# A fused attention and expert-mixture block: row maxima shared out anew, the preparation reordered, the residual added by TensorE

## The diff under test

Three things are changed. First, the maxima of all four groups are shared out in one list over the slots of the mixture and of the first three attention groups, with a "room" for every slot; slots that also normalise or turn back an output get less. Second, the preparation handles the first half of the tokens up to V before the second half's transposes; VectorE normalises the second half after the first half's low parts, and the filler products of TensorE are moved. Third, at the end TensorE adds tiles 4 to 7 of the residual by products with the unit matrix into the output banks, tiles 6 and 7 have a bank each, the last cast is cut in two, VectorE copies instead of adding, and ScalarE copies tile 6.

```diff
-MAX_COST = [64 + len(u[5]) * u[3] for u in MAXU]
-MIX_MAX = [range(0)] * MIX_FIRST + spread(MAX_COST, [1] * (len(MIXU) - TAIL - MIX_FIRST))
-ATT_SLOTS = [u[3] + 128 for u in ATTU]
-ATT_MAX = spread(MAX_COST, ATT_SLOTS[-TAIL:] + ATT_SLOTS[:-TAIL])
+def max_cost(unit):
+    qt, k0, wc, w, piece, heads = unit
+    return len(heads) * (w + (112 if k0 + w == (qt + 1) * P else 64))
+def room(g, i):
+    if g < 0:
+        return 4200 if i >= MIX_FIRST else 0
+    if g == G - 2 and i >= NATT - TAIL or g > G - 2:
+        return 0
+    n = g * NATT + i
+    other = 1600 if n >= 2 and (n - 2) % NATT in HALF_ENDS else 1000 if n >= 4 and (n - 4) % NATT in HALF_ENDS else 0
+    return max(6 * ATTU[i][3] + 420 - other, 0)
+def shares():
+    out = spread([max_cost(u) for u in MAXU] * G,
+                 [room(-1, i) for i in range(len(MIXU))] + [room(g, i) for g in range(G - 1) for i in range(NATT)])
...
-        OUTB = [bank[i] for i in (0, 1, 7, 0)]
+        OUTB = [bank[i] for i in (0, 1, 7)]
+        def out_tile(tt):
+            return bank[tt - 6][:, 0:C] if tt >= 6 else OUTB[tt // 2][:, tt % 2 * C:(tt % 2 + 1) * C]
...
-        PREP = [("x", c, hf) for hf in range(2) for c in range(CC)] + [("v", t) for t in range(TT)] \
+        PREP = [u for hf in range(2) for u in [("x", c, hf) for c in range(CC)] + [("v", 4 * hf + t) for t in range(4)]] \
...
+        LOW_ORDER = sorted((u for u in PREP if u[0] != "cw"), key=lambda u: u[0] != "x")
...
-            act.wait_ge(out_done, 5)
+            act.wait_ge(proj_mm, 4)
+            nc.scalar.activation(xs[:, 6, :], out_tile(6), ACT.Copy).then_inc(out_six, 1)
+            act.wait_ge(out_six, 1)
             act.dma_start(out[:, 6:7, :], xs[:, 6:7, :]).then_inc(out_in, 16)
...
-            weigh()
             chain(measure(3))
             gather(1)
-            deviations(1)
-            norm(range(TT // 2, TT))
+            weigh()
...
+                if u == ("x", CC - 1, 0):
+                    deviations(1)
+                    norm(range(TT // 2, TT))
...
-                    nc.vector.tensor_copy(o_s[m // 2][:, cols], onrm[b][:, :]).then_inc(last_done, 1)
+                    if m == 2 * G - 2:
+                        nc.vector.tensor_copy(o_s[m // 2][:, cols], onrm[b][:, :]).then_inc(last_done, 1)
+                    else:
+                        for part in (slice(0, HALF // 2), slice(HALF // 2, HALF)):
+                            nc.vector.tensor_copy(o_s[m // 2][:, HALF + part.start:HALF + part.stop],
+                                                  onrm[b][:, part]).then_inc(last_done, 1)
...
-            for tt in range(4, TT):
-                add_tile(tt)
+            dve.wait_ge(proj_mm, 3)
+            nc.vector.tensor_copy(xs[:, 4:6, :].rearrange("p t c -> p (t c)"), OUTB[2][:, :]).then_inc(out_done, 1)
+            dve.wait_ge(proj_mm, 5)
+            nc.vector.tensor_copy(xs[:, 7, :], out_tile(7)).then_inc(out_done, 1)
...
                 if u == ("x", CC - 1, 0):
-                    keep_warm(6)
+                    keep_warm(12)
                 if i == LAST_X:
-                    keep_warm(3)
+                    pe.wait_ge(prep_lo, lows(i - 7))
+                    pe.wait_ge(prep_hi, i - 6)
+                    keep_warm(3, bank[(i + 1) % 8])
...
                 if b == 3 and groups[0] == 0:
-                    pe.wait_ge(out_done, 1)
+                    pe.wait_ge(out_done, 2)
...
             values(G - 1, NATT - 1)
+            pe.wait_ge(mix_added, 4)
+            for tt in range(4, TT):
+                nc.tensor.matmul(out_tile(tt), identf[:, :], xs[:, tt, :], start=False, stop=False, skip_group_check=True)
             still = identf[:, :].bitcast(BF16)
-            for _ in range(22):
+            for _ in range(10):
```

More of the change, by code:

```diff
@@ L138, in thirds, with share, joins @@
     return [items[n * k // 3:n * (k + 1) // 3] for k in range(3)]
-MAX_COST = [64 + len(u[5]) * u[3] for u in MAXU]
 MIX_FIRST = 3
 TAIL = 3
-MIX_MAX = [range(0)] * MIX_FIRST + spread(MAX_COST, [1] * (len(MIXU) - TAIL - MIX_FIRST))
-ATT_SLOTS = [u[3] + 128 for u in ATTU]
-ATT_MAX = spread(MAX_COST, ATT_SLOTS[-TAIL:] + ATT_SLOTS[:-TAIL])
-def slot_maxima(g, i):
[L153 to L158, removed]
+def max_cost(unit):
[12 more added lines that the diff above has]
+                 [room(-1, i) for i in range(len(MIXU))] + [room(g, i) for g in range(G - 1) for i in range(NATT)])
+    for s in range(len(out) - 1):
+        edge = out[s].start // len(MAXU) * len(MAXU) + len(MAXU)
+        if out[s].stop > edge:
+            out[s], out[s + 1] = range(out[s].start, edge), range(edge, out[s + 1].stop)
+    return out
+SHARES = shares()
+def share(g, i):
+    s = i if g < 0 else len(MIXU) + g * NATT + i
+    return SHARES[s] if 0 <= s < len(SHARES) else range(0)
+def slot_maxima(g, i):
+    return [divmod(k, len(MAXU)) for k in share(g, i)]
+def joins(g, i):
+    k = share(g, i)
+    return k.stop // len(MAXU) - 1 if len(k) and k.stop % len(MAXU) == 0 else None
 def turns(g, i):
-    return g + 1 < G and i == (NATT if g >= 0 else len(MIXU)) - TAIL - 1
-IN_MIXTURE = NMAX + ATT_MAX[TAIL - 1].stop
+    if g < 0:
+        return joins(g, i - 1)
+    return joins(g, i - 1) if i else joins(-1, len(MIXU) - 1) if g == 0 else joins(g - 1, NATT - 1)
+IN_MIXTURE = share(-1, len(MIXU) - 1).stop + sum(turns(-1, f) is not None for f in range(len(MIXU)))
 def max_banks():
@@ L288, in block_kernel @@
         proj_mm, out_done, out_in = sem("proj_mm"), sem("out_done"), sem("out_in")
-        PREP = [("x", c, hf) for hf in range(2) for c in range(CC)] + [("v", t) for t in range(TT)] \
+        out_six = sem("out_six")
+        PREP = [u for hf in range(2) for u in [("x", c, hf) for c in range(CC)] + [("v", 4 * hf + t) for t in range(4)]] \
             + [("qk", b, hf) for b in (0, 1, 2) for hf in range(2)] + [("cw", hf) for hf in range(2)] \
@@ L297, in block_kernel @@
         ROUTE_AT = [unit[("qk", 0, 0)], unit[("qk", 0, 1)], unit[("qk", 1, 0)]]
+        LOW_ORDER = sorted((u for u in PREP if u[0] != "cw"), key=lambda u: u[0] != "x")
         def lows(i):
-            return sum(u[0] != "cw" for u in PREP[:i + 1])
+            return LOW_ORDER.index(PREP[i]) + 1
         block = ctx.enter_context(nc.Block())
@@ L399, in _ @@
             for i in range(3):
-                sp.wait_ge(out_done, i + 1 + i // 2)
+                sp.wait_ge(out_done, i + 1)
                 sp.dma_start(out[:, 2 * i:2 * i + 2, :], xs[:, 2 * i:2 * i + 2, :]).then_inc(out_in, 16)
-            sp.wait_ge(out_done, 6)
+            sp.wait_ge(out_done, 4)
             sp.dma_start(out[:, 7:8, :], xs[:, 7:8, :]).then_inc(out_in, 16)
@@ L554, in _ @@
             nc.scalar.activation(wT[0][:, :, 2 * C:], wvr_raw[:, :, :], ACT.Copy).then_inc(wv_hi, 1)
-            act.wait_ge(var_done, 2)
-            nc.scalar.activation(root[:, 4:8], veps[:, 4:8], ACT.Sqrt).then_inc(root_done, 1)
             def split_expert(e):
@@ L573, in _ @@
                     nc.scalar.activation(rroot[:, :], rveps[:, :], ACT.Sqrt).then_inc(rroot_done, 1)
-                if u in (("v", 0), ("v", 3)):
-                    c = u[1] // 3
+                if u in (("v", 4), ("v", 6)):
+                    c = u[1] // 2 - 2
                     act.wait_ge(weff_done, c + 1)
@@ L591, in _ @@
                     ins.then_inc(prep_hi, 1)
+                if u == ("x", CC - 1, 0):
+                    act.wait_ge(var_done, 2)
+                    nc.scalar.activation(root[:, 4:8], veps[:, 4:8], ACT.Sqrt).then_inc(root_done, 1)
                 if u in FIRST_SPLITS:
@@ L760, in _ @@
             norm(range(TT // 2))
-            weigh()
             chain(measure(3))
             gather(1)
-            deviations(1)
-            norm(range(TT // 2, TT))
-            for i, u in enumerate(PREP):
+            weigh()
+            for u in LOW_ORDER:
+                i = unit[u]
                 b = bank[i % 8]
-                if u[0] == "cw":
-                    continue
                 if u == ("x", 0, 1):
@@ L863, in _ @@
                 mix_gate(f)
-                if f and turns(-1, f - 1):
-                    split_max(0)
+                if turns(-1, f) is not None:
+                    split_max(turns(-1, f))
                 for gi in parts[0]:
@@ L876, in _ @@
                     row_max(*gi)
-                if turns(-1, f):
-                    join_max(0)
+                if joins(-1, f) is not None:
+                    join_max(joins(-1, f))
             def add_mixture(b):
@@ L946, in add_out @@
                 nc.vector.tensor_tensor(r, r, OUTB[b][:, :], ALU.add).then_inc(out_done, 1)
[L948 to L952, removed]
             for g in range(G):
@@ L957, in _ @@
                     n = g * NATT + i
-                    if i and turns(g, i - 1):
-                        split_max(g + 1)
+                    if turns(g, i) is not None:
+                        split_max(turns(g, i))
```

(36 more changed lines are left out.)

## The program it belongs to

```python
xn = _layernorm(x, axis=-1)
# attention: 16 heads of 16 channels, 8 of them "low"; weights scaled per head
fused = jnp.einsum('btc,fc->btf', x, W_attn)          # x is xn here
Qf = jnp.concatenate([ws * Q_std, Qf_low], axis=-1)
Kf = jnp.concatenate([ws * K_std, Kf_low], axis=-1)
out = _causal_attention(Qf, Kf, V)
out = out.transpose(0, 2, 1, 3).reshape(B, T, C)
attn = jnp.einsum('btc,oc->bto', out, W_proj)
# mixture: 8 experts of width 128, the two best per token
probs = softmax(router_in @ router_w.T); topw, topi = top_k(probs, 2)
a = silu(einsum('td,edf->tef', flat, gate_w)) * einsum('td,edf->tef', flat, up_w)
y = einsum('ted,te->td', einsum('tef,efd->ted', a, down_w), cw) * SCALE
return x + attn + y
```

## Where the time went without the edit

| | before |
|---|---|
| time, median of 3 | 253.9 us |
| the profiled execution's own time | 253.56 us |
| its span | 251.8 us |
| TensorE busy | 234.6 us (93%) |
| VectorE busy | 174.9 us (69%) |
| ScalarE busy | 117.4 us (47%) |
| GpSimd busy | 122.7 us (49%) |
| chain that ended last, by engine | PE 40%, DVE 18%, POOL 16%, DMA 7% |

### Its profile

The page is one execution under the profiler, slowest core; times in us unless marked ns, Lnnn a source line. Parts: engine busy times, 40 slices in busy tenths (PEclk is TensorE's granted clock), DMA queues, the critical chain, the costliest instruction groups (busy, mean ns, idle before and its releaser), DMA issues.

```text
span 251.8 us, 4029 instructions
## 1 busy us (share of the span) xinstructions
PE 234.6 (93%) x1359; PEld 157.1 (62%) x1359; DVE 174.9 (69%) x515; ACT 117.4 (47%) x239; POOL 122.7 (49%) x173
## 2 busy tenths in 40 slices
PE   7769999989899999999899999999999999999981
PEld 2359876778787878788755555545554453666541
DVE  2995764467777686887679998899988995116033
ACT  2147853320202213000366757567675678785830
POOL 8268972967686984844332600546005370263100
PEclk9979999999999999999999999999999999999997
DMA  6922049969750499510000002950000000001102
GB/s 202 405 85 105 3 78 231 268 134 129 129 168 1 95 146 138 124 47 0 3 1 0 0 8 27 150 82 1 7 3 0 0 3 7 0 3 49 35 3 85
DMA packets 6990, 18.59 MB, mean 74 GB/s; under 512 B 1708, under 2 KB 2220, under 8 KB 6068
## 3 DMA queue, kind: packets, MB, share of 16 engines
q1 hardware_dynamic: 6376, 17.60, 31.4%
q10 hardware_dynamic: 592, 0.71, 0.9%
HBM read 10.77 MB, written 1.08 MB: 47 GB/s over the span
## 4 chain that ended last, share of the span: by engine, by line
PE 40%; DVE 18%; POOL 16%; DMA 7%; issue 7%; ACT 5%; SPq 5%; DVEq 0%; ACTq 0%; POOLq 0%
PE banks L1128 12%; PE banks L1111 10%; PE banks L1039 6%; DMA cwb<-cw_scratch 5%; DVE banks L837 5%; POOL act_t L477 4%; DVE mx L832 4%; PE banks L1061 3%; ACT prob L637 3%; PE banks L1147 3%; SPq L329 3%; POOL gate_up_lo L460 3%; PE banks L1021 2%; DMA xs<-in_x 2%; PE banks L1073 2%
## 5 line engine op out<-in xcount | busy, mean ns | idle before, releaser
L637 ACT ACTIVATE prob<-banks 128x512 f32<-128x512 f32 (+2 forms) x160 | 76.9, 560 | 31.1 <-PE banks L1111 30.8
L1039 PE MATMUL banks<-k_stack,q_stack 128*128 128x512 f32 (+3 forms) x192 | 62.6, 358 | 3.3 <-DVE mx L837 1.9
L837 DVE CUSTOM_DVE_ANT_0 banks<-banks,mask_w 128x128 f32<-128x128 f32 (+3 forms) x128 | 59.4, 512 | 2.0 <-PE banks L1039 1.5
L499 POOL TENSOR_SCALAR_AFFINE_SELECT prob<-prob 128x256 f32<-128x256 f32 x64 | 25.3, 406 | 71.6 <-ACT prob L637 70.9
L1111 PE MATMUL banks<-q_stack,k_stack 128*128 128x512 f32 (+2 forms) x160 | 58.5, 404 | 0.0
L1111 PEld LDWEIGHTS banks<-q_stack,k_stack 128*128 128x128 f32 x160 | 28.6, 188 | 31.2 <-ACT prob L637 22.5
L832 DVE TENSOR_REDUCE mx<-banks 128x1 f32<-128x512 f32 x64 | 41.5, 682 | 5.0 <-PE banks L1039 4.9
L1039 PEld LDWEIGHTS banks<-k_stack,q_stack 128*128 128x128 f32 x192 | 34.7, 188 | 14.1 <-DVE mx L837 6.8
L1128 PE MATMUL banks<-prob,v_aug 128*32 128x512 f32 (+3 forms) x384 | 40.9, 497 | 1.5 <-ACT prob L637 1.1
L615 ACT ACTIVATE act_t<-banks 128x512 f32<-128x512 f32 x16 | 9.6, 598 | 48.6 <-PE banks L1061 48.4
L482 POOL TENSOR_TENSOR act_lo<-act_t,act_hi 128x512 fp32r<-128x512 f32 x15 | 19.3, 1287 | 21.3 <-DVE act_hi L820 21.3
(11 more groups left out here) (151 smaller groups left out, 334.6 us busy)
## 6 DMA issues: line engine op xcount, KB each, us to landing
cwb<-cw_scratch SPq DMA_DIRECT2D x16, 256.0 KB, 5.0
eraw<-in_w_exp SPq DMA_DIRECT2D x4, 768.0 KB, 7.2
q_stack<-qT_hi SPq DMA_DIRECT2D x16, 128.0 KB, 4.7
k_stack<-kT_hi SPq DMA_DIRECT2D x16, 128.0 KB, 4.8
xs<-in_x SPq DMA_DIRECT2D x1, 1024.0 KB, 4.8
q_stack<-qT_lo SPq DMA_DIRECT2D x8, 128.0 KB, 4.8
k_stack<-kT_lo SPq DMA_DIRECT2D x8, 128.0 KB, 6.5
xs<-in_x SPq DMA_DIRECT2D x3, 256.0 KB, 4.7
```

The costliest lines, as they stand in the source:

```text
L499: pool.affine_select(out=part, in_=part, compare_op=ALU.is_ge, fill=0.0, base=0, pattern=[[0, 2], [1, P]], channel_multiplier=-1).then_inc ...
L637: nc.scalar.activation(prob[n % 3][:, heads[0]:heads[-1] + 1, 0:w], STB[s % 4][:, 0:len(heads) * w].rearrange("p (h q) -> p h q", h=len(he ...
L837: ins = nc.vector.tensor_tensor_reduce(src, src, mask_w[:, HALF - w:HALF], 1.0, MASKED, ALU.add, ALU.max, mx[g % 2][:, piece, slot(hh), qt ...
L1039: ins = nc.tensor.matmul(max_bank(g, i)[:, j * wc:(j + 1) * wc], qst[g % 3][:, slot(hh), qt * P:(qt + 1) * P], kst[g % 3][:, hh // 2, k0:k ...
```

## Expected

The prediction took VectorE, in order behind its maxima, to limit attention, and TensorE to have little room in the mixture. Attention -6, mixture +3, end -0.7, start -0.3 gave -4.0 us, from 253.9 to 249.9 us, range 246.5 to 253.2.

## On the chip

New time over old: 1.0282, so slower.

The changed kernel takes 260.67 us (median of 6 runs, 260.15 to 262.04) against 253.7 us before (now the median of six runs). The ratio is 1.0282, 95% interval 1.0257 to 1.0306: slower, about 7 us. The profiled execution has a span of 258.6 us against 251.8 us, so the two traces hold 6.8 us of the difference.

What follows compares the result with a forecast made beforehand.

Steps and rivals of the forecast that it cites:

- The price in the mixture: Mixture: 0.35 of a group of maxima moves in; 5.5 us of TensorE records, perhaps half in issue time; charged 3 us.
- freeing it of 8.8 us: Attention: VectorE, taken as the limit, loses 0.35 of a group of maxima, 8.8 us; about 6 us shortens attention.
- With the better spread: Attention: with the maxima better spread over slots, about 6 us of the 8.8 shortens it, the rest meeting TensorE.
- a credit of 0.3 us: Start: first half's V products go ahead, against a later second normalisation and GpSimd's weights and clear; 0.3 us gained.
- The end: After attention: residual already in the banks, a half-length cast, ScalarE taking one tile; last store about 0.7 us sooner.
- The strongest way to the other side: TensorE bounds mixture and attention: attention gives 2.8 us, mixture loses about 6, ends give 1; 256.1 us; slower had 0.08.

## Review

### Why the prediction was wrong

The prediction was 249.9 us, 4 us faster; the kernel took 260.67 us, 7 us slower. The main cause of the outcome is the new sharing of the row maxima: put into the old kernel alone it gives 259.88 us against 253.5, and with the number of units in the mixture and the proportions in attention put back, the rest of the change takes 254.6 us against 253.88 (ratio 1.0022, interval 0.9996 to 1.0048). A unit is one score product of TensorE with VectorE's maximum of it, and a slot is one step of the mixture or of an attention group, in which units are laid. The sharing has two faults: it puts thirteen more units into the mixture (the expert branch), which took 8.2 us longer, and it deals the rest badly over the slots of attention, worth 5.7 us with as many units there as before.

**The price in the mixture was charged at 3 us; it was 8.2.** The step that failed took TensorE as the engine that pays and VectorE as having room, since it was busy 13.82 of 20 us. The room could not be used. The stretch grew from 78.26 to 86.43 us and VectorE's work in it from 57.02 to 65.07, so its idle time stayed at 21 us: thirteen more units cost 0.63 us each, about the VectorE time of a unit. With the maxima of the mixture read over 64 columns only, and all score products kept, the stretch fell to 80.48 us; of the 2.2 us that then remained above the kernel before, about 1.2 us came from a stretch at TensorE's lower clock (0.50 of full, the 1.2 GHz level), in which two blocks of products took 1.94 and 2.07 us instead of 1.39 and 1.44. In the program the score units of the mixture rotate over two PSUM banks. In the trace VectorE frees a bank, then come the last score unit, the gate products (1.40 us), the tanh (0.61 us), and VectorE's next step. The Trainium skill, "PSUM — Partial Sum Buffer", section "The four PSUM rules", says that one product's output fits in one bank, which 512 float32 columns fill; here each 512-column score unit does take a bank. That two banks are too few is argued from this order and not tested, as the mixture uses the other six. Making the gate products earlier cut VectorE's wait for the tanh from 18.0 to 4.2 us and put 17.3 us of waiting for scores in its place, with the mixture at 89.20 us: the order of that one block is not the cause.

The prediction's remark that the high part of the activations (`act_hi`, a VectorE cast) would wait behind more maxima was right. GpSimd's waits for it in the mixture, before and after (us in total, times, longest):

```profile
POOL act_lo L482 <- DVE act_hi L820: 21.3, 15, 3.4
```

```profile
POOL act_lo L524 <- DVE act_hi L865: 31.2, 15, 4.2
```

**VectorE was taken as the limit of attention, and freeing it of 8.8 us was to bring 6.** It was not the limit; attention gave back 1.9 us. With VectorE's maxima beside attention cut short in the kernel before (36.8 us less work, TensorE's part unchanged) attention went from 121.19 to 117.14 us. The Trainium skill, "Perfetto Trace Analysis", section "Identifying the Most-Contended Engine", calls occupancy a fair measure of how close VectorE is to its roofline, and matmul busy time not a good one for TensorE. The second half agrees with this trace: with the same products, TensorE's busy time in attention fell from 118.12 to 114.74 us when VectorE's maxima were cut. VectorE's own 26.74 of 30 us said little of what less work for it would bring. What a unit costs depends on its slot: in a narrow slot (128 queries) the interval from one slot's values products (TensorE's sum of V by the exponentials) to the next one's was 1.66 us with two units and 1.66 us with none, in a wide one (512 queries) 2.62 us with four units and 3.66 with six.

**"With the better spread" was wrong in sign.** The new rooms, which weight the slots, follow the width of a slot six to one and take units off where an output is normalised, so they empty the narrow slots, where units are free, and fill the wide ones. At the same 53 units in the mixture and 107 beside attention the new rooms took 125.37 us for attention and the old proportions 119.68: 5.7 us. Under the new rooms, moving the thirteen units out did shorten attention by 6.0 us (125.37 to 119.33). That this is the size that was forecast is luck, as the step behind it was wrong: it only paid back what the rooms had cost against the kernel before (121.19 to 125.37, 4.2 us), and 1.9 us was left. What moving the units would bring under the old proportions was not run.

**At the start a credit of 0.3 us turned out a cost of about 1.2.** The first weighting by GpSimd starts at 41.92, 42.25 and 42.88 us in the three profiles with the old preparation and at 43.39 to 43.66 in the five with the new. The second half is normalised from 16.02 us instead of 14.11. The loads of the score stacks begin at 34.89 us instead of 33.54. They wait for a clear by GpSimd and for the last low part of Q by VectorE, and both came later: the clear ended at 34.58 instead of 33.52, the low part at 34.79 instead of 33.40. The prediction named the later normalisation and a clear of GpSimd, and let the earlier V products outweigh them; they did not. The preparation was not run alone.

**The end came nearly as forecast.** The last store was to go out about 0.7 us sooner; from the start of the last values it went out 0.48 us sooner (6.46 us instead of 6.94). The stretch from the last values to the end of the span fell from 10.10 to 9.45 us, and lies between 9.45 and 9.55 in every profile with the new end.

The strongest way to the other side, as the prediction put it, had TensorE bound both stages, attention giving back 2.8 us and the mixture losing 6 as its GpSimd loop is stretched behind VectorE's maxima, for 256.1 us. Its direction held, and so did the longer wait of GpSimd for VectorE (21.3 to 31.2 us). TensorE as the limit did not hold in the mixture, where the units cost VectorE's time, and it had no term for the rooms.

### What to carry to other kernels

Price filler work by the slot it goes into, not by an average: here units cost 0 us in a narrow attention slot, 0.52 us each in a wide one (from four units to six) and 0.63 us each in the mixture. An engine that is idle a quarter of a stretch has no room if its idle time is the other side of a loop. Compare its busy and idle time before and after: if the idle time stays, as the 21 us did here, the work was probably added to a loop, and cutting that engine's work alone is the test. When a change alters both how much is moved and how it is spread, hold one fixed: with the amount alone put back the kernel still took 259.73 us, and with both put back 254.6. Read the granted clock of a stretch before explaining a difference of a microsecond or two in it: the same mixture took 79.36 us at full clock and 80.52 us with some 3 us at half of it.

### What the runs showed of the hardware that was not expected

Cutting a row reduction to 64 columns does not make it nearly free. Mean durations on VectorE, by shape, beside attention of the kernel before, with each maximum there read over 64 columns (count, busy us, mean ns):

```profile
L843 DVE CUSTOM_DVE_ANT_0 banks<-banks,mask_w 128x64 f32<-128x64 f32 x80 | 16.6, 240 | 12.7 <-PE banks L1046 11.8
L843 DVE DVE_READ_ACCUMULATOR2_ANT mx<- 128x1 f32 x80 | 11.1, 138 | 0.0
L838 DVE TENSOR_REDUCE mx<-banks 128x1 f32<-128x64 f32 x47 | 10.4, 222 | 17.1 <-PE banks L1046 17.1
```

A plain reduction of 64 columns takes 222 ns, one of 512 columns 682 ns in the kernel before: an eighth of the columns for a third of the time. The masked form has a second record for reading the accumulator back, 128 to 145 ns in the kernel before over widths from 128 to 512 columns; it overlaps the end of the record ahead of it.
